# First node stage of a four-layer graph network: moments taken one block later, reciprocal root spread over two blocks, scaling and store lags of five and six

**Profiler page.** The page is one execution under the profiler, slowest core; times in us unless marked ns, Lnnn a source line. Parts: engine busy times, 40 slices in busy tenths (PEclk is TensorE's granted clock), DMA queues, the critical chain, the costliest instruction groups (busy, mean ns, idle before and its releaser), DMA issues.

```text
span 3921.3 us, 103759 instructions
## 1 busy us (share of the span) xinstructions
PE 3473.4 (89%) x26652; PEld 3214.1 (82%) x26652; DVE 2717.1 (69%) x10501; ACT 2204.0 (56%) x6014; POOL 2495.6 (64%) x2969
## 2 busy tenths in 40 slices
PE   2899997666599999899989999899989999988886
PEld 1799997665599999777779999877779999977775
DVE  3577775888666666588856666588866666657776
ACT  0344443666544444477745555477756666657777
POOL 1577776888667777566667777400046666658887
PEclk9899998889799999999989999999989999989999
DMA  9622223777522222499822222388832222127775
GB/s 356 246 64 62 60 54 114 256 254 258 165 58 59 58 55 50 128 299 301 282 71 63 61 59 54 97 297 298 297 85 54 53 52 50 45 96 240 242 241 201
DMA packets 424012, 572.02 MB, mean 146 GB/s; under 512 B 218794, under 2 KB 242344, under 8 KB 419590
## 3 DMA queue, kind: packets, MB, share of 16 engines
q1 hardware_dynamic: 280742, 289.28, 24.9%
q10 hardware_dynamic: 61488, 166.57, 10.9%
q0 software_dynamic: 81680, 114.98, 10.8%
HBM read 356.01 MB, written 233.79 MB: 150 GB/s over the span
## 4 chain that ended last, share of the span: by engine, by line
PE 63%; ACT 11%; issue 8%; DVE 7%; DMA 5%; POOL 2%; ACTq 2%; DVEq 1%; SPq 0%; POOLq 0%
PE bank L757 17%; PE bank L790 12%; ACT arena L1035 6%; PE bank L800 5%; PE bank L747 4%; PE bank L813 3%; PE bank L810 3%; PE bank L764 3%; PE bank L805 3%; PE bank L782 3%; ACT same_all L1023 2%; PE bank L866 2%; DVE stats L1366 2%; PE bank L869 2%; DVE arena L1359 2%
## 5 line engine op out<-in xcount | busy, mean ns | idle before, releaser
L544 POOL DMA_INDIRECT aggregates<-arena,meta x784 | 792.1, 1010 | 456.2 <-issue 250.4
L757 PE MATMUL bank<-same_all,msg 128*98 (+1 forms) x6272 | 759.0, 275 | 0.0
L531 POOL DMA_INDIRECT xg<-x_after,meta x588 | 587.8, 1000 | 250.8 <-issue 247.3
L757 PEld LDWEIGHTS bank<-same_all,msg 128*98 128x98 f32 x6272 | 715.8, 167 | 0.3 <-issue 0.3
L1035 ACT ACTIVATE arena<-arena,shift,rstd 128x160 f32<-128x160 f32 x1500 | 658.4, 513 | 65.6 <-DVE shift L1301 63.0
L947 ACT ACTIVATE w<-bank 1x162 f32<-1x162 f32 (+1 forms) x784 | 257.9, 329 | 737.9 <-PE bank L790 736.3
L790 PE MATMUL bank<-w,arena 98*128 98x32 f32 (+1 forms) x4704 | 627.0, 270 | 0.0
L790 PEld LDWEIGHTS bank<-w,arena 98*128 98x128 f32 x4704 | 589.0, 192 | 0.0
L1010 ACT ACTIVATE nT<-bank 128x640 f32<-128x640 f32 x400 | 282.1, 705 | 363.2 <-PE bank L869 177.5
L1366 DVE BATCH_NORM_STATS2 stats<-arena 128x6 f32<-128x160 f32 x1600 | 454.9, 314 | 43.7 <-DVE arena L1359 8.9
L1254 DVE TENSOR_TENSOR arena<-bank,yv 128x192 f32<-128x192 f32 x294 | 105.2, 358 | 471.4 <-PE bank L810 287.9
(11 more groups left out here) (156 smaller groups left out, 7264.4 us busy)
## 6 DMA issues: line engine op xcount, KB each, us to landing
arena<-aggregates SPq DMA_DIRECT2D x400, 324.0 KB
x_after<-arena ACTq DMA_DIRECT2D x300, 320.0 KB
arena<-x_after SPq DMA_DIRECT2D x300, 320.0 KB, 3.9
aggregates<-arena ACTq DMA_DIRECT2D x25, 1296.0 KB, 13.9
arena<-nodes SPq DMA_DIRECT2D x100, 320.0 KB, 3.3
out<-arena ACTq DMA_DIRECT2D x100, 320.0 KB
same_all<-sorted_dst SPq DMA_DIRECT2D x7, 1792.0 KB, 13.0
aggregates<-arena,meta POOLq DMA_INDIRECT x784, 2.3
```

Of the source, the lines that this page charges most:

```text
L531: gp.indirect_dma_start(xg[:, k % XGR, 4 + t * F:4 + (t + 1) * F], None, xtab[l], at).then_inc(gathered[k], 16)
L544: gp.indirect_dma_start(agg, at, tot[:, kk % TRING, t, 0:AW], None, bounds_check=NP - 1, oob_is_err=False).then_inc(spread[kk], 16)
L757: last = nc.tensor.matmul(bank[5 + t][0:MR, c * P:(c + 1) * P], msg[:, k2, t, c, :], same_all[:, bass.ds(here[t], P)], start=True, stop=True)
```

**Timings so far.**

| quantity | value |
|---|---|
| median of 3 runs (lowest, highest) | 3920.7 us (3919.57, 3922.26) |
| profiled execution | 3923.14 us, span 3921.3 us |
| busy in the span: PE, DVE, ACT, POOL | 89%, 69%, 56%, 64% |
| L1359 in layer 0: 400 instructions, first and last start | 662.0 us, 1045.6 us |
| DMA from 680 to 1040 us | 249 GB/s; x loads land 3.5 us after their issue (median) |

**Task.**

```python
def _layernorm(x, axis=-1, eps=1e-05):
    m = jnp.mean(x, axis=axis, keepdims=True)
    v = jnp.var(x, axis=axis, keepdims=True)
    return (x - m) / jnp.sqrt(v + eps)

# end of _L0_gnn_ref: agg is the segment sum over the edges
conv = jnp.concatenate([c_s, c_v.reshape(n, -1)], axis=1)
sc = jnp.concatenate([sc_s, sc_v.reshape(n, -1)], axis=1)
angle = 0.1 * (ms @ W3) * node_attr * (1.0 / np.sqrt(MUL0 + MUL1))
cos, sin = (jnp.cos(angle), jnp.sin(angle))
return cos * sc + sin * conv

x = _layernorm(x + _L0_gnn_ref(...), axis=-1)   # then three more layers
```

**Patch.** In the node stage of layer 0, VectorE now takes the moments of block b-1 between the products and the statistics of block b. The 13 root steps of a pair, which stood between the products, statistics and moments of one even block, are spread: four between the statistics of an even block, four between the products, four between the moments and one in the statistics of the next odd block. The scaling is issued five blocks behind in place of four, the store six behind in place of five. The ring keeps its 8 slots. `BEHIND`, `APPLY_LAG[0]` and `STORE_LAG[0]` concern layer 0 alone.

```diff
--- before.py
+++ after.py
@@ -30,9 +30,10 @@
 EA = 38
 RING = 8
 TRING = 4
+BEHIND = (0,)
 SQRT_LAG = [2, 2, 2, 3]
-APPLY_LAG = [4, 3, 3, 4]
-STORE_LAG = [5, 4, 4, 5]
+APPLY_LAG = [5, 3, 3, 4]
+STORE_LAG = [6, 4, 4, 5]
 A_LEAD = [5, 2, 2, 2]
 QUAD = 4
 NRING = 8
@@ -1285,7 +1286,8 @@
                     k2 = k % 2
                     base = b * 2 + 2 * l * NBLK
                     kk, tt = back(k, turn, 1, NRING)
-                    ka = (k - 2) % NRING if k % 2 == 0 else 0
+                    odd = k % 2
+                    ka = (k - 2 - odd) % NRING
                     stt = nc.vector.scalar_tensor_tensor
 
                     v, a, c, found = (bank[7][:, 8 * n:8 * n + 8].rearrange("p (r t) -> p r t", r=2) for n in range(4))
@@ -1300,25 +1302,25 @@
                     ops.append(lambda: nc.vector.tensor_copy(R, found))
                     ops.append(lambda: stt(out=shift[:, ka:ka + 2, :], in0=mv[:, ka:ka + 2, :, 0], scalar=-1.0, in1=found,
                                            op0=ALU.mult, op1=ALU.mult))
-                    done = [0]
-                    rooted = l == 0 and k % 2 == 0 and within(b, 2, NBLK + 1)
+                    done = [QUAD if odd else 0]
+                    rooted = l == 0 and within(b, 2, NBLK + 2)
 
                     def root(n=1):
                         for _ in range(n):
                             i = done[0]
-                            if not rooted or i > ROOT_OPS:
+                            if not rooted or i > ROOT_OPS or i >= QUAD and not odd:
                                 return
                             if i == 0:
                                 dve.wait_ge(mv_ready, b)
                             else:
-                                dve.wait_ge(root_chain, (b - 2) * ROOT_OPS + 2 * i)
+                                dve.wait_ge(root_chain, (b - 2 - odd) * ROOT_OPS + 2 * i)
                             if i < ROOT_OPS:
                                 ops[i]().then_inc(root_chain, 2)
                             else:
                                 ops[i]().then_inc(shift_ready, 2)
                             done[0] += 1
 
-                    late = 2 if l == 3 else 1
+                    late = 2 if l == 3 else 3 if l in BEHIND else 1
                     ki, ti = back(k, turn, late, NRING)
 
                     def inverse():
@@ -1359,7 +1361,8 @@
                                 last = stt(out=row, in0=ob[:, o:o + F], scalar=gate, in1=row, op0=ALU.mult, op1=ALU.add)
                                 if j == tiles[-1]:
                                     last.then_inc(y_stt, 1)
-                                root()
+                                if odd:
+                                    root()
 
                     def statistics(ks):
                         for j in range(BT):
@@ -1377,7 +1380,8 @@
                             last = nc.vector.bn_aggr(mv[:, ks, j, :], stats[:, ks % 2, j, :])
                             if j == BT - 1:
                                 last.then_inc(mv_ready, 1)
-                            root(2 if j == BT - 1 else 1)
+                            if odd:
+                                root()
 
                     if l == 3:
                         if within(b, 0, NBLK):
@@ -1394,8 +1398,23 @@
                             inverse()
                             negated_mean()
                         return
+                    if l in BEHIND:
+                        if within(b, 0, NBLK):
+                            products()
+                        if within(b, 1, NBLK + 1):
+                            dve.wait_ge(stats_ready, node_count(l, b - 1))
+                            alone(dve, passed["dve"])
+                            moments(kk)
+                        if within(b, 0, NBLK):
+                            dve.wait_ge(y_stt, base + 2)
+                            dve.sem_inc(y_sum, 1)
+                            statistics(k)
+                        else:
+                            root(ROOT_OPS + 1)
+                            inverse()
+                            negated_mean()
+                        return
                     if not within(b, 0, NBLK):
-                        root(ROOT_OPS + 1)
                         inverse()
                         negated_mean()
                         return
@@ -1407,7 +1426,7 @@
                     alone(dve, passed["dve"])
                     moments(k)
 
-                steps(dve, 0, NBLK + (2 if l == 3 else 1), NODE_STEADY, node_vectors, NRING)
+                steps(dve, 0, NBLK + (2 if l in (0, 3) else 3 if l in BEHIND else 1), NODE_STEADY, node_vectors, NRING)
 
                 if l == 1:
                     dve.wait_ge(marks_kept, NPAIR)
```

**Effect.** The kernel now needs 0.77% more time.

| kernel | median of the runs | ratio to before, 95% interval |
|---|---|---|
| before | 3921.17 us (8 runs, 3918.03 to 3928.54) | 1 |
| changed | 3951.5 us (8 runs, 3947.05 to 3955.47) | 1.0077 [1.0066, 1.0088] |

The change costs 30 us. It lies in the stage that was edited: the first and the last product of VectorE in layer 0 (L1359 before, L1361 now) start at 665.7 and 1078.8 us, 413.1 us apart, against 383.6 us before. That is 4.13 us a block instead of 3.84, and 29.5 of the 30 us.

A forecast was written before the change was run, and what follows sets the result against it. VectorE was taken to bound the first node stage; its new order would gain 40 to 45 us, the later store's slot loop at 3.7 us a block would leave 14 to 15 of 3920.7, giving 3906 us, range 3878 to 3932.

The forecast's parts named there:

- VectorE bounds the stage.: First node stage: VectorE is the limit, busy 35.2 of 40 us against GpSimd 33.6 and TensorE 27.8, 3.84 us a block.
- VectorE's new order saves about 0.4 us a block.: First node stage: fewer drains and moved root steps leave VectorE alone about 3.4 us a block, a 40 to 45 us gain.
- The later store takes most of it back; the slot loop closes at 3.5 to 4.3 us a block, say 3.7.: x slot's store, reload, transposes, copy and scaling: 10.6 to 12.9 us for three blocks; 3.7 a block leaves 14 to 15 gained.
- a more even pace: First node stage: transfers that now come in pairs should shorten, so 3.7 us a block was taken.
- my worst case: Slot loop: transfers stay as long as now, it closes at 4.0 us a block, time 3937 us; chance of slower 0.21.
- No slack even with three blocks between.: One slot before the change: store at 892.13, reload at 897.66, transposes at 900.89 just as data landed, 8.8 us.

**Why the prediction was wrong.**

The prediction was 3906 us (3878 to 3932), a gain of 14 to 15 us. The measured time is 3951.5 us, 30 us slower. Main cause: the scaling and the store of each block come one block later while the ring keeps its 8 slots, so a slot is refilled for a block two blocks ahead instead of three, and SyncE's later issues wait with it, above all the aggregate load that stands behind the reload. With only the scaling and store lags raised by one, and VectorE's order as before, the kernel took 3951.8 us: the whole loss. With the aggregate load moved ahead of the reload in the changed kernel, it took 3925.7 us: 26 of the 30 us came back.

- **"VectorE bounds the stage."** Right for the kernel before. Cutting its reload of x to a quarter left its time at 3923.8 us against 3923.5.
- **"VectorE's new order saves about 0.4 us a block."** Right in kind, and close in size. In the run with the aggregate load issued early and a quarter of the reload, VectorE's products of two successive even steps start at 851.74 and 859.16 us, 7.42 us for this one pair with 0.74 us of waiting in it, so 3.34 us of its own for each block; I had put about 3.4. The gain over the old order with the same reload, and the aggregate load where it was, is 29 us; I had put 40 to 45. What is missing is GpSimd's: in that kernel it is busy 35.8 of 40 us, its instructions make up the chain of waits where I looked, and the stage takes 3.53 us a block, where I had taken 3.4.
- **"The later store takes most of it back; the slot loop closes at 3.5 to 4.3 us a block, say 3.7."** This is the step that failed. The stage took 4.13 us a block, and (4.13 - 3.7) x 100 = 43 us is nearly the whole distance from 3906 to 3951.5 us. It failed in two ways. I chose 3.7 on the hope that a more even pace would shorten the transfers. It did not: in the first node stage reloads land after 4.1 us (median, 700 to 1040 us), against 3.5 before. But longer reloads are not the cause of the loss either: with the lags alone raised they landed after 3.3 us, and the loss was the same. The second way is the next point. Even my worst case, 4.0 us a block and 3937 us, was short by 15 us.
- **The path that I did not follow.** I traced the slot only through x: store, reload, transposes, copy, scaling, a loop of three blocks. The aggregate load of block b+5 is issued behind the reload in SyncE's program, and so it too waits for a store, though its own buffer is nearly always free: with this load issued first, SyncE waited for GpSimd to free a buffer for only 5.5 us from 700 to 1040 us, and 233.0 us for stores. GpSimd's angle steps need that load for the four blocks ahead, and ScalarE's sines, scaling and next store follow. In the changed kernel that is the loop on the chain of waits, 17.4 us for four blocks where I looked, and 17.15 us with the lags alone raised. That 4.13 lies between my 3.5 and 4.3 is therefore luck: these bounds were reckoned for another loop. Issuing the aggregate load ahead of the reload, with no other edit, brought the time from 3951.5 to 3925.7 us. What then remained was a loop through x, at 3.86 us a block, not 3.7. It takes back all that the new order saves: with a quarter of the reload the time fell further, to 3895.0 us.
- **"No slack even with three blocks between."** I read that from one slot of the kernel before, where TensorE stood 0.82 us for x. Over the stretch from 700 to 1040 us it waited for x only 15 times, 7.8 us in all. That place was not typical, and the slot's loop did not hold the kernel before: its time stayed the same with a quarter of the reload.
- **The lag can't simply be put back.** With VectorE's new order and the scaling and store lags of before, the kernel took 3952.2 us, and I had expected anything from no change to a gain of 26 us. There the root of a pair ends one step later than the old one did, ScalarE stands 76.7 us waiting for it ahead of the scaling, and the next block's copy stands behind the scaling. That the two partial changes and the whole one all cost 30 us, where a sum would give 60, fits with their lists of waits: each meets a limit of its own (with the lags alone TensorE's wait for x, 94.3 us; with the order alone ScalarE's wait for the root), and limits of different loops do not add.
- **TensorE's clock** is lower in the changed kernel, 0.67 to 0.87 of full speed in windows of 40 us between 800 and 1000 us, against 0.85 to 0.96 before, and five transposes take 1.30 us at the lower level (1.2 GHz) and 0.74 us near the higher (2.4 GHz). From 870 to 925 us of the changed kernel the six groups of transposes that take 1.30 us stand behind waits of 1.31 to 2.04 us for x, and the others, behind shorter waits, take 0.74 us. But with the aggregate load issued early, waits of 2.40 and 2.68 us were followed by transposes of 0.73 and 0.74 us. So idle time for x goes with the low level here and does not explain it alone. TensorE does not stand in the loop through the aggregates from 905 to 925 us, so the clock is no part of that; a turn of the loop through x becomes up to 0.6 us longer by the transposes at the lower level. No run separated this share.

The Trainium skill, page "Perfetto Trace Analysis", section "Optimization Strategy", says that a gap which repeats on the engine that should be saturated can mean too few buffers for the next tile. The trace agrees in part: with one block less of lookahead VectorE, which bound the stage before, stood 36 times for GpSimd's addition, 66.1 us, and TensorE 59 times for x, 110.7 us. But 26 of the 30 us came back with the same buffers, by the order of two issues. The Trainium skill, page "DMA: Bandwidth & Descriptors", section "Anatomy of one DMA — SWDGE (gpsimd) path", gives a DMA about 2.0 us fixed and its bytes over 436 GB/s; for 320 KB that makes an estimate of 2.8 us. That is for a DMA which GpSimd issues, and these stores are ScalarE's. The store in the changed kernel's chain took 2.66 us, near to it, but another of the same size took 4.40 us with the aggregate load issued early, at 257 GB/s (940 to 975 us), so in this stage the measured times under load decide.

**What to carry to other kernels.**

A lag in a ring is paid in lookahead: slots less store lag is the number of blocks in which a store has to land, a reload to be issued and to land, and its readers to run. Before deepening a pipeline to free the busiest engine, add up that loop under load, and follow every issue that stands behind the wait for the store in the same engine's program, not only the reload itself. An issue whose own buffer is free belongs ahead of such a wait; here that was worth 26 us.

**What the runs showed of the hardware that was not expected.**

On VectorE four independent moments of 0.17 us each take 0.37 us together, but alternating with root steps that each wait for the one before, four moments and the four root steps among them run from 904.35 to 905.55 us, 1.2 us: about 0.28 us for each dependent step. Among the statistics, 0.32 us each, the same steps add about 0.06 us each: the statistics start 0.29 us apart with a step between, and four without steps take 1.00 us, 0.23 us apart. And the rate of transfers does not tell how long one takes: the same 320 KB reload landed after 4.1 us in the changed kernel and after 3.3 us with the lags alone raised, both at 233 GB/s, and after 3.5 us before at 248 GB/s (medians, 700 to 1040 us).
